# A new global step order for a two-layer cross-attention and mixture-of-experts kernel

## The chip, the cores and the metric

The kernel runs on the 8 cores of one Trainium2 chip. All cores run the same program on different rows: cores 0 to 3 serve batch 0, cores 4 to 7 batch 1. The metric is the device time in microseconds (us) of the slowest core.

A core has engines that run independent instruction queues, each strictly in order: TensorE (PE; its weight loads are shown apart as PEld), VectorE (DVE), ScalarE (ACT), GpSimd (POOL) and SyncE (SP), which issues all the DMAs here. They meet only at semaphores.

## What is computed

Two layers run one after the other on x (2 x 512 x 128). The context has 77 rows, there are 16 heads of width 8, and 8 experts of hidden width 512.

```
# layer 0
q  = ln(x);            x = x + mha(q, q)                # self-attention (sa)
qc = ln(x); kv = ln(ctx); x = x + mha(qc, kv)           # cross-attention (ca), query norm "caq"
h  = ln(x); x = x + sum over top-2 experts of gate * (gelu(h @ fc1) @ fc2)
# layer 1
x = ln1(x + causal_attention(x))
x = ln2(x + cross_attention(x, ctx))
x = ln3(x + sum over top-2 experts of gate * (gelu(x @ w1) @ w2))
```

## The kernel before

Each core computes layer 0 for all 512 rows of its batch, as two halves of 256, and layer 1 for its own 128 rows. The four attentions are numbered a = 0 (self, layer 0), 1 (cross, layer 0), 2 (causal self, layer 1) and 3 (cross, layer 1). One item is (a, half h, head pair-of-groups gp): 8 heads.

**The list.** A string `ORDER` names every step of the program once. `plan()` expands it, and each engine walks the whole list and emits, in that order, its own part of each step. So the list is the order of work on every engine at once, and an instruction that must wait holds everything behind it on its engine. Five or six kinds of step matter here:

- `norma`, `normb`, `normc`: statistics, a Newton root and the normalized rows, all on DVE; `turn` transposes the result on PE and ACT copies it out.
- `kproj`, `qproj`, `ckproj`, `vproj`, `cvproj`: projections. PE multiplies; for the first three ACT then writes a high part (L474) and DVE the rest (L890).
- `max a h gp m`: one 128x512 (a = 0), 128x256 (a = 2) or 128x308 (a = 1, 3) score product on PE (L632, L641 and L642, L646) into a bank, and one reduction on DVE (L933, L938) that frees the bank. An item of a = 0 or 2 has 16.
- `mcols`, `mt`: after an item's last max, two or three small DVE operations (L954, L955) put the maxima in columns; PE transposes them (L655), and DVE subtracts them into the queries (L964). Only then can the item's first `unit` run.
- `unit`: four score products on PE (L694; a = 2: L677, L678), then one exponential on ACT (L517) into one of 6 buffers P. `av`: 16 products on PE (L724) that consume two units. An item of a = 0 has 8 units and 4 av.
- `oev`, `otr`, `aturn`, `oproj`: output of an item to SBUF, transpose, division, transpose, projection, and the add onto `resid` (L987).
- `fc1` (PE, then gelu on ACT), `fc2` (PE, then a gated accumulation on DVE, L1061), `route`, `rsoft`, `rgate`, `gturn`, `gbias`: the experts.
- `resid`, `qzero`, `wsplit` and the second half of `ckproj` (L443, `kc_m`) run on POOL; `wsplit` makes the high and low parts of one layer-0 expert's fc1 weights, 8 in all (L454, L456). `wload`, `watt` and the first half of `wsplit` are DMA issues of SP.

**Banks.** All projections, transposes, maxima and fc2 results take turns in a ring of three PSUM banks, in list order: a step's PE part waits until the step three places earlier in the ring has been read. Units and fc1 share two larger buffers in turn. The av products of all items accumulate in one buffer, so the next item's first av waits for `oev`.

The first four projections go to the large buffers instead (`EARLY`). The masked copies of the keys, `k_m`, are made by DMA from `k_st` once both halves of a `kproj 0 gp` are there (L343 to L346).

Of the kernel before, what the change touches and what calls it, by code (L numbers as in the profile page):

```python
# [89 lines left out]
ORDER = """
    resid 0 0; resid 0 1; norma sa; normb sa; norma ctx; normc sa; turn sa; normb ctx; normc ctx; kproj 0 1 0;
    turn ctx; kproj 0 0 0; qproj 0 1 0; kproj 0 1 1; maskr; qproj 0 0 0; ckproj 0; vproj 0; kproj 0 0 1; qproj 0 0 1;
    qproj 0 1 1; max 0 0 1 *6; max 0 0 0 *16; max 0 0 1; mcols 0 0 0; max 0 0 1; mt 0 0 0; max 0 1 0 *2; unit 0 0 0;
    max 0 0 1 *2; unit 0 0 0; max 0 0 1 *2; unit 0 0 0; max 0 0 1; unit 0 0 0; max 0 1 0 *2; unit 0 0 0; max 0 1 0;
    max 0 0 1; av 0 0 0; max 0 0 1 *2; unit 0 0 0; max 0 1 0; mcols 0 0 1; unit 0 0 0; max 0 1 0 *2; av 0 0 0;
    mt 0 0 1; unit 0 0 0; max 0 1 0 *2; av 0 0 0; max 0 1 0; unit 0 0 1; max 0 1 1; max 0 1 0; unit 0 0 1; max 0 1 0;
    max 0 1 1; unit 0 0 1; max 0 1 0; av 0 0 0; max 0 1 0; oev 0 0 0; max 0 1 0; unit 0 0 1; max 0 1 1; unit 0 0 1;
    mcols 0 1 0; max 0 1 1; av 0 0 1; max 0 1 1 *2; unit 0 0 1; mt 0 1 0; max 0 1 1; unit 0 0 1; max 0 1 1;  # L100
    unit 0 0 1; max 0 1 1; av 0 0 1; max 0 1 1; unit 0 1 0 *2; max 0 1 1 *3; av 0 0 1; max 0 1 1; unit 0 1 0;
    max 0 1 1 *2; unit 0 1 0; otr 0 0 0; mcols 0 1 1; av 0 0 1; oev 0 0 1; unit 0 1 0 *2; wsplit; otr 0 0 1;
    av 0 1 0; aturn 0 0; mt 0 1 1; unit 0 1 0 *2; wsplit; oproj 0 0; norma caq 0; normb caq 0; wsplit *2; av 0 1 0;
    unit 0 1 1 *2; av 0 1 0; unit 0 1 1; av 0 1 0; oev 0 1 0; wsplit *2; unit 0 1 1; normc caq 0; turn caq 0;
    unit 0 1 1; otr 0 1 0; av 0 1 1; qproj 1 0 0; qproj 1 0 1; unit 0 1 1 *2; av 0 1 1; max 1 0 0 *2; wsplit *2;
    unit 0 1 1; qzero; max 1 0 0 *2; mcols 1 0 0; av 0 1 1; max 1 0 1 *2; av 0 1 1; oev 0 1 1; max 1 0 1 *2;
    otr 0 1 1; mt 1 0 0; resid 1 0; mcols 1 0 1; aturn 0 1; cvproj 0; mt 1 0 1; oproj 0 1; watt 2; unit 1 0 0 *2;
    unit 1 0 1; av 1 0 0; oev 1 0 0; unit 1 0 1; norma caq 1; normb caq 1; normc caq 1; turn caq 1; otr 1 0 0;
    qproj 1 1 0; qproj 1 1 1; av 1 0 1; oev 1 0 1; otr 1 0 1; max 1 1 1; max 1 1 0 *4; max 1 1 1; aturn 1 0;
    mcols 1 1 0; max 1 1 1 *2; mt 1 1 0; oproj 1 0; resid 1 1; mcols 1 1 1; norma moe 0; unit 1 1 0; mt 1 1 1;  # L110
    unit 1 1 0; unit 1 1 1 *2; av 1 1 0; oev 1 1 0; normb moe 0; normc moe 0; turn moe 0; turn ctx1; otr 1 1 0;
    av 1 1 1; oev 1 1 1; otr 1 1 1; route 0 0; fc1 0 0; rgate 0 0; aturn 1 1; fc1 0 0 *2; oproj 1 1; norma moe 1;
    gturn 0 0; fc2 0 0 *2; normb moe 1; normc moe 1; fc1 0 0 *2; fc2 0 0 *2; fc1 0 0 *2; turn moe 1; fc2 0 0; watt 3;
    fc2 0 0; fc1 0 0; fc1 0 1; route 0 1; gbias 0 0; fc2 0 0; rgate 0 1; fc1 0 1; fc2 0 0; fc1 0 1; wload; fc2 0 1;
    resid 2 0; turn x1 0; fc2 0 1; qproj 2 0 1; kproj 2 1 0; fc1 0 1; kproj 2 0 0; fc1 0 1; max 2 0 1; gturn 0 1;
    fc1 0 1; max 2 0 1; qproj 2 0 0; fc1 0 1; fc2 0 1 *3; max 2 0 0; fc2 0 1; max 2 0 0 *2; fc1 0 1; max 2 0 0;
    fc2 0 1 *2; gbias 0 1; wload; max 2 0 1; wload *3; max 2 0 1; turn x1 1; max 2 0 0 *2; kproj 2 0 1;
    max 2 0 0 *10; max 2 0 1; mcols 2 0 0; max 2 0 1; mt 2 0 0; kproj 2 1 1; max 2 0 1 *2; unit 2 0 0 *2;
    max 2 0 1 *6; wload *3; max 2 0 1 *2; mcols 2 0 1; cvproj 1; unit 2 0 0 *2; mt 2 0 1; vproj 2; ckproj 1;
    unit 2 0 1 *2; av 2 0 0; unit 2 0 1; av 2 0 0; oev 2 0 0; unit 2 0 1; av 2 0 1 *2; oev 2 0 1; otr 2 0 0;  # L120
    otr 2 0 1; aturn 2 0; oproj 2 0; norma ln1; normb ln1; normc ln1; resid 3 0; turn ln1; qproj 3 0 0; max 3 0 0 *2;
    mcols 3 0 0; mt 3 0 0; qproj 3 0 1; unit 3 0 0 *2; max 3 0 1 *2; mcols 3 0 1; av 3 0 0; oev 3 0 0; mt 3 0 1;
    unit 3 0 1 *2; av 3 0 1; oev 3 0 1; otr 3 0 0; otr 3 0 1; aturn 3 0; oproj 3 0; norma ln2; normb ln2; normc ln2;
    resid 4 0; turn ln2; route 1 0; rsoft 1 0; fc1 1 0 *2; rgate 1 0; fc1 1 0 *2; fc2 1 0 *2; fc1 1 0 *2; fc2 1 0;
    fc1 1 0; gturn 1 0; fc2 1 0 *2; gbias 1 0; fc1 1 0; fc2 1 0 *3; norma ln3; normb ln3; final
"""


def plan():
# [1038 lines left out]
```

## Time and profile before

| what | value |
|---|---|
| median of 3 runs | 270.37 us (269.63 to 270.69) |
| profiled execution, span of the slowest core | 268.9 us |
| spans of the 8 cores | 266.5 to 268.9 us |
| PE, DVE, ACT, POOL busy | 220.7, 170.0, 130.0, 44.7 us |
| mean granted TensorE clock of the slowest core | 0.891 |

The span runs from the first to the last instruction of the slowest core in the one profiled execution; the profile gives no other time for it. What lies around it (starting and ending a run) is in the runs' times: the median is 1.5 us above this span. Busy shares are means over stages that differ much: PE is close to busy throughout from about 48 to 188 us and waits in chains before and after.

### The profile page before, as it was taken

Reading aid. Unit: us, or ns where it says so; the run is one execution under the profiler, and the core shown is the slowest. Engines: PE = TensorE matmul, PEld = TensorE weight load, DVE = VectorE, ACT = ScalarE, POOL = GpSimd, SP = SyncE. Lnnn points to the kernel's source line nnn. Section 1 sums busy time; section 2 is a strip of 40 time slices with the busy share of each in tenths; the row PEclk is TensorE's granted clock in tenths of the full one; section 3 lists DMA queues with packets and bytes.
Section 4 is the critical chain, followed back from the end, with each engine's and each line's share of the span. In section 5 each row is a group of like instructions: output and inputs, shape, how many; then the busy total and the mean of one; then the engine's idle time right before and its main releaser. Section 6 shows DMA issues by size and latency. Waiting matters only on the chain. (4 is left out here: it accounts for less than half of the span.)

```text
span 268.9 us, 4677 instructions; the slowest of 8 cores (266.5 to 268.9 us)
## 1 busy us (share of the span) xinstructions
PE 220.7 (82%) x1691; PEld 177.0 (66%) x1691; DVE 170.0 (63%) x520; ACT 130.0 (48%) x245; POOL 44.7 (17%) x67
## 2 busy tenths in 40 slices
...
DMA packets 7390, 14.26 MB, mean 53 GB/s; under 512 B 883, under 2 KB 1736, under 8 KB 7368
## 3 DMA queue, kind: packets, MB, share of 16 engines
...
## 5 line engine op out<-in xcount | busy, mean ns | idle before, releaser
L517 ACT ACTIVATE P<-ps_sc 128x1024 f32<-128x1024 f32 (+2 forms) x46 | 43.6, 986 | 36.5 <-PE ps_sc L694 36.3
L933 DVE TENSOR_REDUCE m_raw<-ps_ring 128x1 f32<-128x512 f32 (+1 forms) x96 | 52.0, 594 | 5.2 <-PE ps_ring L632 2.7
L527 ACT ACTIVATE P<-ps_sc,cols 128x256 f32<-128x256 f32 (+1 forms) x96 | 33.7, 449 | 22.8 <-PE ps_sc L796 19.4
L809 PE MATMUL ps_ring<-w,P 128*128 128x128 f32 x320 | 38.2, 275 | 0.0
L809 PEld LDWEIGHTS ps_ring<-w,P 128*128 128x128 f32 x320 | 36.9, 192 | 0.2
L632 PE MATMUL ps_ring<-k_m,q 128*128 128x512 f32 x64 | 28.9, 547 | 2.1 <-DMA k_m<-k_st 1.6
L1061 DVE SCALAR_TENSOR_TENSOR x<-ps_ring,comb,x 128x128 f32<-128x128 f32 x39 | 12.2, 347 | 28.9 <-PE ps_ring L809 27.4
L474 ACT ACTIVATE hi_part<-ps_ring,cols 128x256 fp32r<-128x256 f32 (+2 forms) x40 | 18.0, 524 | 20.5 <-PE ps_ring L581 10.0
L632 PEld LDWEIGHTS ps_ring<-k_m,q 128*128 128x128 f32 x64 | 13.7, 226 | 12.4 <-DVE m_raw L933 7.4
L724 PE MATMUL ps_o<-P,v_aug 128*32 128x256 f32 (+1 forms) x384 | 21.5, 349 | 0.2 <-ACT P L517 0.2
L694 PE MATMUL ps_sc<-q,k_m 128*128 128x256 f32 x128 | 21.2, 295 | 0.0
L694 PEld LDWEIGHTS ps_sc<-q,k_m 128*128 128x128 f32 x128 | 18.6, 194 | 3.7 <-ACT P L517 1.1
L794 PE MATMUL ps_sc<-mT_hi,w_hi 128*128 128x256 f32 x64 | 19.2, 301 | 0.1
L443 POOL TENSOR_SCALAR kc_m<-kc,cols 128x312 fp32r<-128x312 f32 x8 | 8.4, 1066 | 64.0 <-DVE kc L890 64.0
L796 PE MATMUL ps_sc<-mT_hi,w_lo 128*128 128x256 f32 x64 | 18.1, 283 | 0.0
L795 PE MATMUL ps_sc<-mT_lo,w_hi 128*128 128x256 f32 x64 | 18.0, 282 | 0.0
L554 PE MATMUL ps_o<-ident 128*128 128x128 f32 x40 | 6.8, 351 | 11.4 <-DVE ident_r L828 11.4
L724 PEld LDWEIGHTS ps_o<-P,v_aug 128*32 128x32 f32 x384 | 9.9, 109 | 7.5 <-issue 2.5
L554 PEld LDWEIGHTS ps_o<-ident 128*128 128x128 f32 x40 | 6.6, 264 | 11.4 <-DVE ident_r L828 11.4
L890 DVE SCALAR_TENSOR_TENSOR q<-ps_ring,cols,hi_part 128x256 fp32r<-128x256 f32 (+1 forms) x18 | 7.3, 449 | 10.4 <-ACT hi_part L474 10.0
L641 PE MATMUL ps_ring<-mask_r,ident_r 128*128 128x256 f32 x32 | 11.6, 379 | 2.4 <-DVE k_m L890 2.4
L890 DVE SCALAR_TENSOR_TENSOR k_m<-ps_ring,cols,hi_part 32x128 fp32r<-32x128 f32 (+1 forms) x24 | 9.1, 392 | 6.1 <-ACT hi_part L474 5.2
...
## 6 DMA issues: line engine op xcount, KB each, us to landing
...
```

Of the source, the lines that this page charges most:

```text
L474: ins = act.activation(hi_part[i % HI_PARTS][:, c:c + w], bank[:, c:c + w], ACT.Identity, bias=col(bias + low[0]), scale=col(low[1]))
L517: act.activation(P[t % PRING][0:p, :, 0:w], ps_sc[t % 2][0:p, :, 0:w], ACT.Exp, scale=float(HD) ** -0.5, **hidden_keys).then_inc(wide_done, 1)
L527: ins = act.activation(dst, src, ACT.Gelu, bias=col(COL_B1 + (L * E + e) * NC + c))
L632: pe.matmul(bank[:, :], q[a][:, 2 * gp + g, q0 + t * 128:q0 + (t + 1) * 128], k_m[:, 2 * gp + g, j, :], start=True, stop=True).then_inc(ba ...
L694: ins = pe.matmul(sc[0:p, jj, i * nq:(i + 1) * nq], keys, q[a][:, g, qs], start=True, stop=True)
L724: ins = pe.matmul(ps_o[R * j:R * (j + 1), 0:nq], vals, pr, start=g == 0 and kb == 0, stop=g == 1 and kb == last)
L794: pe.matmul(dst, w_hi[e][:, m], mT_hi[:, n], start=True, stop=False)
L795: pe.matmul(dst, w_hi[e][:, m], mT_lo[:, n], start=False, stop=False)
L796: ins = pe.matmul(dst, w_lo[e][:, m], mT_hi[:, n], start=False, stop=True)
L809: ins = pe.matmul(bank[:, i * 128:(i + 1) * 128], hidden(P[t % PRING], L, c)[:, i * 128:(i + 1) * 128], w, start=c == 0, stop=c == NC - 1)
L890: return dve.scalar_tensor_tensor(dst, bank[r, c:c + w], cols[r, bias:bias + 1], hi_part[i % HI_PARTS][r, c:c + w].bitcast(f32), ALU.add, ...
L933: dve.tensor_reduce(m_raw[i % 2][:, t, g, j:j + 1], bank[:, 0:S if a == 0 else S // HALVES], AX.X, ALU.max).then_inc(bank_done, 1)
```

## The change

The string `ORDER` is written anew from the first to the last step. It holds the same 406 steps; only their places differ. The list of items, written by hand before, is now derived from the order of the first av of each item; it comes out the same.

```
-ITEMS = [(0, 0, 0), (0, 0, 1), (0, 1, 0), (0, 1, 1), (1, 0, 0), (1, 0, 1), (1, 1, 0), (1, 1, 1),
-         (2, 0, 0), (2, 0, 1), (3, 0, 0), (3, 0, 1)]
-ITEM = {it: i for i, it in enumerate(ITEMS)}
...
-    qproj 0 1 1; max 0 0 1 *6; max 0 0 0 *16; max 0 0 1; mcols 0 0 0; max 0 0 1; mt 0 0 0; max 0 1 0 *2; unit 0 0 0;
...
+    normc ctx; qproj 0 1 0; qproj 0 0 0; qproj 0 1 1; kproj 0 1 1; qproj 0 0 1; max 0 0 0 *16; mcols 0 0 0; vproj 0;
+    turn ctx; mt 0 0 0; max 0 0 1 *2; unit 0 0 0; max 0 0 1; unit 0 0 0; wsplit; max 0 1 0; resid 0 0; max 0 0 1 *2;
...
+ITEMS = [s[1:4] for s in PLAN if s[0] == "av" and s[4] == 0]
+ITEM = {it: i for i, it in enumerate(ITEMS)}
```

Since two lines more stand above `build`, a line Ln of before is L(n+2) in the changed kernel.

DVE, from the last projections to the first item's maxima in the queries. `m_raw` are raw maxima, `kc` the context keys, `v_aug` the values. Before:

```order
L890 SCALAR_TENSOR_TENSOR kc<-ps_ring,cols,hi_part 128x78 x4
L924 TENSOR_TENSOR v_aug<-ps_ring,rows 128x4x4x8 x4
L890 SCALAR_TENSOR_TENSOR k_st<-ps_sc,cols,hi_part 128x256 x2
L890 SCALAR_TENSOR_TENSOR q<-ps_ring,cols,hi_part 128x256 x4
L933 TENSOR_REDUCE m_raw<-ps_ring 128x1 x23
L954 TENSOR_SCALAR m_cols<-m_raw 128x16
L955 SCALAR_TENSOR_TENSOR m_cols<-m_raw,m_cols 128x16
L933 TENSOR_REDUCE m_raw<-ps_ring 128x1
L964 TENSOR_TENSOR q<-ps_ring,q 128x2x256
```

The same place on DVE, with the change:

```order
L892 SCALAR_TENSOR_TENSOR k_st<-ps_ring,cols,hi_part 128x256 x2
L892 SCALAR_TENSOR_TENSOR q<-ps_ring,cols,hi_part 128x256 x2
L935 TENSOR_REDUCE m_raw<-ps_ring 128x1 x16
L956 TENSOR_SCALAR m_cols<-m_raw 128x16
L957 SCALAR_TENSOR_TENSOR m_cols<-m_raw,m_cols 128x16
L926 TENSOR_TENSOR v_aug<-ps_ring,rows 128x4x4x8 x4
L966 TENSOR_TENSOR q<-ps_ring,q 128x2x256
```

Eight of the 24 maxima and the context keys have left; the values stand behind the maxima instead of ahead of them.

POOL, from the context keys of layer 0 to the low part of the expert inputs. Before:

```order
L443 TENSOR_SCALAR kc_m<-kc,cols 128x4x78 x4
L454 CAST w_hi<-w_raw 128x512
L456 TENSOR_TENSOR w_lo<-w_raw,w_hi 128x512
...
L454 CAST w_hi<-w_raw 128x512
L456 TENSOR_TENSOR w_lo<-w_raw,w_hi 128x512
L436 MEMSET k_m 128x4x512
L418 TENSOR_TENSOR res<-x,rows 128x256 x2
L448 TENSOR_TENSOR mT_lo<-mT,mT_hi 128x256 x2
```

The same place on POOL, with the change; five splits stand ahead of these rows:

```order
L445 TENSOR_SCALAR kc_m<-kc,cols 128x4x78 x4
L420 TENSOR_TENSOR res<-x,rows 128x256
L456 CAST w_hi<-w_raw 128x512
L458 TENSOR_TENSOR w_lo<-w_raw,w_hi 128x512
L438 MEMSET k_m 128x4x512
L420 TENSOR_TENSOR res<-x,rows 128x256
L456 CAST w_hi<-w_raw 128x512
L458 TENSOR_TENSOR w_lo<-w_raw,w_hi 128x512
L456 CAST w_hi<-w_raw 128x512
L458 TENSOR_TENSOR w_lo<-w_raw,w_hi 128x512
L420 TENSOR_TENSOR res<-x,rows 128x256
```

Before, all eight splits (two of them shown) stood ahead of the clearing of `k_m` (`qzero`); now two stand behind it.

DVE, in the second half of the layer-0 experts, where the first projections of layer 1 begin: the rows of 32x128 write the queries of one `qproj 2`, those of 128x256 the keys, and `x` is the accumulation of fc2. Before:

```order
L1061 SCALAR_TENSOR_TENSOR x<-ps_ring,comb,x 128x128 x6
L890 SCALAR_TENSOR_TENSOR k_m<-ps_ring,cols,hi_part 32x128 x8
L890 SCALAR_TENSOR_TENSOR k_m<-ps_ring,cols,hi_part 128x256 x4
L933 TENSOR_REDUCE m_raw<-ps_ring 128x1 x2
L890 SCALAR_TENSOR_TENSOR k_m<-ps_ring,cols,hi_part 32x128 x8
L1061 SCALAR_TENSOR_TENSOR x<-ps_ring,comb,x 128x128 x6
```

With the change:

```order
L1063 SCALAR_TENSOR_TENSOR x<-ps_ring,comb,x 128x128 x6
L892 SCALAR_TENSOR_TENSOR k_m<-ps_ring,cols,hi_part 32x128 x8
L892 SCALAR_TENSOR_TENSOR k_m<-ps_ring,cols,hi_part 128x256 x2
L892 SCALAR_TENSOR_TENSOR k_m<-ps_ring,cols,hi_part 32x128 x8
L892 SCALAR_TENSOR_TENSOR k_m<-ps_ring,cols,hi_part 128x256 x2
L935 TENSOR_REDUCE m_raw<-ps_ring 128x1
L1063 SCALAR_TENSOR_TENSOR x<-ps_ring,comb,x 128x128 x2
```

The second set of queries has moved ahead of the first maximum, which reads it.

## Rows read from the trace of the kernel before

**Rows 1.** Windows: stretch, length, busy us (instructions) per engine, granted clock, DMA.

```profile
40.00:50.00 10.00, 8.12 (x21) 4.84 (x21) 9.11 (x16) 0.51 (x1) 6.13 (x7) 0.50 0.62 176
60.00:70.00 10.00, 10.00 (x91) 6.93 (x90) 9.09 (x17) 6.41 (x8) 0.00 (x0) 1.00 0.00 0
```

**Rows 2.** Timeline to the first unit: start, duration, instruction [idle before it <-releaser].

```profile
12.89 1.42 POOL L418 TENSOR_TENSOR res<-x,rows 128x256 f32<-128x256 f32 x2
...
15.94 0.29 DVE L855 BATCH_NORM_STATS2 stats<-ctx_x 77x6 f32<-77x128 f32 x1
...
25.91 6.21 SPq L346 DMA_DIRECT2D k_m<-k_st  x8
...
30.78 1.02 PE L632 MATMUL ps_ring<-k_m,q 128*128 128x512 f32 x3 [1.58 <-DMA k_m<-k_st]
31.28 13.91 DVE L933 TENSOR_REDUCE m_raw<-ps_ring 128x1 f32<-128x512 f32 x23
...
47.49 0.69 DVE L964 TENSOR_TENSOR q<-ps_ring,q 128x512 fp32r<-128x512 f32 x1 [0.31 <-PE ps_ring L655]
...
48.23 1.22 PE L694 MATMUL ps_sc<-q,k_m 128*128 128x256 f32 x4
```

**Rows 3.** Timeline of PE while maxima and units are mixed, and the last unit.

```profile
63.16 0.74 PE L632 MATMUL ps_ring<-k_m,q 128*128 128x512 f32 x2
63.74 0.63 PE L694 MATMUL ps_sc<-q,k_m 128*128 128x256 f32 x4
64.22 0.39 PE L632 MATMUL ps_ring<-k_m,q 128*128 128x512 f32 x1
64.54 1.07 PE L724 MATMUL ps_o<-P,v_aug 128*32 128x256 f32 x16
...
95.16 0.64 PE L694 MATMUL ps_sc<-q,k_m 128*128 128x256 f32 x4
```

**Rows 4.** Timeline of POOL and DVE: a split, the clearing of k_m, the later add.

```profile
56.51 0.61 POOL L454 CAST w_hi<-w_raw 128x512 fp32r<-128x512 f32 x1
...
57.20 1.28 POOL L456 TENSOR_TENSOR w_lo<-w_raw,w_hi 128x512 fp32r<-128x512 f32 x1
...
57.42 1.09 DVE L954 TENSOR_SCALAR m_cols<-m_raw 128x16 fp32r<-128x16 f32 x1
...
95.92 1.81 POOL L436 MEMSET k_m<- 128x2048 f32 x1 [37.45 <-PE ps_sc L694]
...
102.77 0.41 DVE L987 TENSOR_TENSOR x<-ps_ring,res 128x256 f32<-128x256 f32 x1
```

**Rows 5.** Timeline of PE and DVE around the two query projections of layer 1.

```profile
163.01 0.61 PE L592 MATMUL ps_ring<-hT,watt 128*128 128x128 f32 x4
...
168.50 0.36 PE L641 MATMUL ps_ring<-mask_r,ident_r 128*128 128x256 f32 x1 [0.29 <-DVE k_m L890]
...
164.55 3.79 DVE L890 SCALAR_TENSOR_TENSOR k_m<-ps_ring,cols,hi_part 32x128 fp32r<-32x128 f32 x10 [0.73 <-issue]
...
173.00 2.88 DVE L890 SCALAR_TENSOR_TENSOR k_m<-ps_ring,cols,hi_part 32x128 fp32r<-32x128 f32 x8 [1.69 <-ACT hi_part L474]
```

**Rows 6.** Timeline of DVE and POOL in the layer-1 self-attention.

```profile
191.52 4.45 DVE L933 TENSOR_REDUCE m_raw<-ps_ring 128x1 f32<-128x256 f32 x11
...
200.07 0.88 DVE L890 SCALAR_TENSOR_TENSOR k_m<-ps_ring,cols,hi_part 128x256 fp32r<-128x256 f32 x2 [1.24 <-ACT hi_part L474]
...
207.41 0.88 DVE L924 TENSOR_TENSOR v_aug<-ps_ring,rows 128x128 f32<-128x128 f32 x4
...
210.14 4.20 POOL L443 TENSOR_SCALAR kc_m<-kc,cols 128x312 fp32r<-128x312 f32 x4 [51.01 <-DVE kc L890]
```

**Rows 7.** Timeline of the layer-1 cross-attention: second item's maxima, last av.

```profile
230.63 0.86 DVE L938 TENSOR_REDUCE m_raw<-ps_ring 128x4 f32<-128x308 f32 x2 [0.74 <-PE ps_ring L646]
...
235.17 1.08 PE L724 MATMUL ps_o<-P,vc_aug 77*32 77x128 f32 x16 [0.77 <-ACT P L517]
```

**Rows 8.** Timeline of PE in the layer-1 experts: the longest wait for ACT.

```profile
253.40 2.16 PE L798 MATMUL ps_sc<-mT,w 128*128 128x128 f32 x16 [1.06 <-ACT P L527]
```

More of the change, by code:

```diff
@@ L98 @@
[L98 to L122, printed above, removed]
@@ L123 @@
[L123 to L125 removed]
+    norma sa; normb sa; normc sa; norma ctx; turn sa; normb ctx; kproj 0 0 0; maskr; kproj 0 1 0; kproj 0 0 1;
+    normc ctx; qproj 0 1 0; qproj 0 0 0; qproj 0 1 1; kproj 0 1 1; qproj 0 0 1; max 0 0 0 *16; mcols 0 0 0; vproj 0;
@@ new lines @@
+    unit 0 1 1 *2; otr 0 1 0; qproj 1 0 1; unit 0 1 1; qproj 1 0 0; av 0 1 1; unit 0 1 1; max 1 0 1; resid 1 0;
+    unit 0 1 1; av 0 1 1; max 1 0 1; wsplit; unit 0 1 1; max 1 0 0 *2; unit 0 1 1; max 1 0 0; max 1 0 1; av 0 1 1;
+    max 1 0 0; qzero; av 0 1 1; mcols 1 0 0; max 1 0 1; mt 1 0 0; oev 0 1 1; resid 0 1; otr 0 1 1; mcols 1 0 1;
+    cvproj 0; aturn 0 1; mt 1 0 1; oproj 0 1; unit 1 0 0 *2; unit 1 0 1; norma caq 1; normb caq 1; av 1 0 0;
+    normc caq 1; oev 1 0 0; turn caq 1; otr 1 0 0; unit 1 0 1; qproj 1 1 0; qproj 1 1 1; av 1 0 1; oev 1 0 1;
@@ new lines @@
+    max 1 1 0; wsplit; otr 1 0 1; wsplit; max 1 1 0 *3; max 1 1 1; mcols 1 1 0; watt 2; aturn 1 0; max 1 1 1 *2;
+    resid 1 1; mt 1 1 0; max 1 1 1; oproj 1 0; unit 1 1 0; mcols 1 1 1; norma moe 0; mt 1 1 1; unit 1 1 0;
+    normb moe 0; unit 1 1 1 *2; normc moe 0; av 1 1 0; oev 1 1 0; turn moe 0; av 1 1 1; oev 1 1 1; otr 1 1 0;
+    otr 1 1 1; fc1 0 0; route 0 0; aturn 1 1; fc1 0 0 *2; oproj 1 1; norma moe 1; rgate 0 0; fc2 0 0; normb moe 1;
+    fc2 0 0; normc moe 1; fc1 0 0; gturn 0 0; fc2 0 0; fc1 0 0 *2; turn moe 1; fc2 0 0; fc1 0 0; gbias 0 0; fc1 0 0;
```

26 lines of the change are left out of this document (22 added, 4 removed).

## The prediction

> **What bounds the kernel now.** I read the windows first: where is PE without a gap, and at which clock? Then the timelines of the stretches in which it is not. Up to the first unit at 48.23 PE is idle or held back: 24 maxima run at DVE's pace (13.91 / 23 = 0.605 us each [rows 2]) while PE is granted half its clock, 0.50 in 40 to 50 us, which is 1.2 GHz [rows 1]. From there to the last unit of the layer-0 self-attention, 95.16 [rows 3], PE starts one group right behind the other: two maxima 63.16 to 63.74, so 0.29 each, four unit products 63.74 to 64.22, 0.48, one max 0.32, one av 1.07. In 60 to 70 us PE is busy for 10.00 of 10, but DVE also for 9.09 [rows 1]. So two engines are near full there, and I take PE as the bound. After a chain of waits (96 to 126) PE is again without a gap through the layer-0 experts; its only wait that matters for this change is 0.29 at 168.50 [rows 5]. From 188 on the kernel is a chain: DVE maxima [rows 6], then one item after the other [rows 7], and experts in which PE waits 1.06 for ACT [rows 8].
>
> The list holds the same 406 steps, so no engine's total changes. What can change is when PE waits. I work against the span, 268.9; the median of the runs lies 1.5 above it, and I carry this over.
>
> **1. The first unit comes earlier: 6.6 us gained.** The key moves now wait for the first and third projection instead of the first and fourth, so they are issued one projection earlier (two DVE operations of about 0.48, as in the 0.88 of [rows 6]: 0.95). The projections themselves start earlier: the two `resid` additions no longer run on POOL during the first norm (1.42), and the context statistics (0.29 and a little) stand behind it; between 0 and 1.9, I take 1.5. From issue to first max stays 30.78 - 25.91 = 4.9. The maxima so start 2.4 earlier, and 16 instead of 23 stand ahead of `mcols`: 7 x 0.605 = 4.2. A max that stood between `mcols` and `mt` also goes, but `vproj` comes there: its PE part of about 2 us at half clock delays `mt`, its DVE additions (0.88) run beside that; against the 2.4 us that before lie between the last of the 23 reductions (45.2) and the subtraction at 47.49 this is no change. Sum 6.6, so the subtraction at about 41 and the first unit near 41.6. Bounds 4.2 (no earlier start) to 7.5.
>
> **2. That time is owed to PE later: 3.9 us lost.** Eight maxima move behind the first unit: 8 x 0.29 = 2.3. `ckproj 0` (8 rows of 78 columns, about 1.0) and one small transpose (0.2) move in too, and two more maxima of the cross-attention come ahead of the last unit (0.5). As PE is the bound, the stretch grows from 95.16 - 48.23 = 46.9 to 50.8. Further, `kc_m` on POOL (4.20 [rows 6]) now begins only after `ckproj`, and the first cross-attention max comes about 4 us later on PE: 0 to 1, I take 0.5 as a new wait. Last unit at about 41.6 + 51.3 = 92.9: 2.2 gained so far.
>
> **3. POOL in the way of DVE: 1.3 lost.** A small DVE operation on SBUF alone waits for the end of the POOL instruction that runs: L954 took 1.09, ending at 58.51, and the split's subtraction ended at 58.48 [rows 4]. Before, all eight splits lay under the maxima, whose reductions from PSUM show no such wait. Now two splits (0.61 + 1.28 = 1.9 each) follow the clearing of `k_m` (1.81) and a `resid` (0.7). POOL is then taken for 6.35 us from the point where the clearing starts, instead of 2.55; the second `mcols` of the cross-attention, due 5.3 after it, waits 1.1. Behind it on DVE are `cvproj`, `mt 1 0 1` and the add of `oproj 0 1`, on PE the product of `oproj 0 1` itself; 102.77 - 95.92 = 6.85 becomes about 7.95, and the next norm, the queries of the second half and all else hang on that add. 0.2 more for a unit that now stands behind a transpose. Bounds 0 and 3.8 (both splits in full).
>
> **4. Layer-0 experts: 3.3 lost.** PE has no gaps here, so each of 4 maxima moved in from later costs its products, about 0.25: 1.0. And `qproj 2 0 0` and `qproj 2 0 1` both stand ahead of the first max, which needs the second. Before: the projection ends on PE at 163.46, DVE writes its 8 parts and the first keys from 164.55 to 168.34, and PE comes to the max at 168.21, a wait of 0.29. Now PE has 0.45 more to do and comes at 168.66 on the same scale; DVE needs 2.88 more, 164.55 + 3.79 + 2.88 = 171.2 [rows 5]. PE stands 2.6, that is 2.3 more than before. Queued behind the max are fc2, fc1 and, through fc1, ACT. Nothing hides it; before, the second set of writes (173.00) lay under fc2 products. Bounds 1.0 (the wait hidden) to 4.
>
> **5. Layer-1 self-attention: 1.2 gained.** Behind the last half's transpose DVE has 20 maxima instead of 24: 4 x 4.45 / 11 = 1.6. Both `kproj` come together, which removes the 1.24 wait for ACT at 200.07. `vproj 2` (0.88) now stands ahead of the second `mt`. So 2.0. Against it `ckproj 1` moves to the end of the attention: its 4.20 on POOL then reaches about 1.9 into the norm `ln1`, whose operations are small ones on SBUF; 0 to 1.9, I take 0.8 [rows 6]. Bounds 0 and 2.9.
>
> **6. Layer-1 cross-attention: 1.35 gained.** Both query projections go first, so the second item's maxima, 230.63 before, follow the first item's directly. The first item's reductions end about 0.5 later, the second item's subtraction comes about 2.8 earlier. But `cvproj 1` (0.45 at half clock) now stands between, and the second av waits for the `oev` of the first in any case: last av at about 233.8 instead of 235.17 [rows 7]. Bounds 0 and 2.8.
>
> **7. Layer-1 experts: 0.4 gained.** The gate's exponential, with its two table loads on ACT, stands behind four fc1 instead of two; PE has fc2 0 and 1 to do meanwhile, so the wait of 1.06 [rows 8] goes, but the last fc2 products still follow each other on PE. 0 to 1.06.
>
> `wload`, `watt` and the DMA half of `wsplit` move in the list but not in time: SP runs through its own steps and waits only for buffers.
>
> **Sum:** 6.6 - 3.9 - 0.5 - 1.3 - 3.3 + 1.2 + 1.35 + 0.4 = 0.55 us. Span 268.35, median 269.8.
>
> **Rivals.**
>
> *A, PE is not the bound in the mixed stretch* (faster). Then the 3.9 us of term 2 are not all owed. DVE has from the first to the fourth `mt` about 46 maxima x 0.605 + 3 x 0.69 + 4 for the rest = 34, PE by the rates above about 36.5 with the same start; were the DVE sum the bound, and PE's overlaps better than its starts show, term 2 costs about 0.6 instead of 3.9: 266.5. For it speaks DVE at 9.09, against it that PE's groups start without a gap [rows 1, 3]. The Trainium skill, "Perfetto Trace Analysis", section Identifying the Most-Contended Engine, says that busy matmul time is no measure of how near TensorE is to its limit, and that the busy share of weight loads is a better one; that is 6.93 of 10 here, so by that rule this rival decides, and the time would be its 266.5.
>
> *B, the waits of PE and DVE add up in the mixed stretch* (slower). With both near full, a max that finds its bank not yet read stops PE, and the units behind it too. Now 46 maxima are mixed in instead of 38. If each loses 0.08 us beyond the sums, 3.7 are lost: 273.5. It makes the kernel slower than before by over 0.5% from 0.04 us per max on. For it: maxima of the mixed stretch come in twos and threes while the ring has three banks; against it: before, 38 lost about 2 us in all.
>
> *C, POOL costs nothing* (faster): DVE's operations slip between POOL's, as the second of the two in [rows 4] may. Terms 3 and 5 then lose 1.9 less: 267.9.
>
> **Chances.** Forecast (268.2 to 271.4) 0.42, of it 0.34 within 0.5%, 0.06 faster, 0.02 slower. A 0.20, C 0.16 (0.02 of it within 0.5%), B 0.22. A difference of 0.5%, 269.0 to 271.7, is about what a measurement of this kernel can tell from none. Faster 0.40, same 0.36, slower 0.24. Range 265.0 to 273.4: it leaves out the lower part of A (about 0.08) and the upper half of B (about 0.11).
>
> **What would show it.** First unit at 41 to 42.5 and last unit of the self-attention at 92 to 94 (A: 90; B: over 95). Two small DVE operations of over 0.5 us beside a split near 95 to 100. A PE wait for `k_m` of 2 to 3 us at the first 128x256 max. No DVE wait for ACT between the layer-1 maxima. The last av of the cross-attention 1 to 1.5 nearer to its norm. I am wrong if the mixed stretch is over 53 us or under 49, or if that PE wait is missing.

## The result and the profile after

The changed kernel takes 264.5 us (median; lowest 263.79) beside 270.23 for the kernel before: ratio 0.9775, 95% interval 0.9751 to 0.98, so 2.25% faster. One of its four runs, 283.34, with a granted clock of 0.77 to 0.82 on the cores 4 to 7, was a slow one and is left out of the ratio. The forecast was "no change", 0.55 us gained, 269.8, and its range ended at 265.0. By these medians 5.7 us were gained, and the time lies 0.5 us below the range.

The next table has, for nine points of the list, how long each stretch took from the start of one instruction to the start of the next: the median over the eight cores of each profiled execution. Medians don't add exactly: the gains add to 6.03, while the median end moved from 265.38 to 259.43, by 5.95.

| stretch | before | after | gain | forecast |
|---|---|---|---|---|
| start to first max | 31.24 | 29.40 | +1.84 | +2.4 |
| to first unit | 17.14 | 13.29 | +3.85 | +4.2 |
| to last unit of `a = 0` | 46.73 | 48.60 | -1.87 | -4.4 |
| to add of `oproj 0 1` | 7.61 | 8.60 | -0.99 | -1.3 |
| to first fc1 | 23.04 | 22.00 | +1.04 | 0 |
| to `gbias 0 1` | 60.83 | 63.34 | -2.51 | -3.3 |
| to add of `a = 2` | 30.01 | 28.72 | +1.29 | +1.2 |
| to add of `a = 3` | 22.04 | 19.46 | +2.58 | +1.35 |
| to last operation | 26.95 | 26.15 | +0.80 | +0.4 |

The page's first part for the changed kernel (busy us, share of the span, instructions) and two of its cores:

```profile
PE 216.7 (82%) x1691; PEld 176.7 (67%) x1691; DVE 168.1 (64%) x520; ACT 130.1 (49%) x245; POOL 44.6 (17%) x67
```

```profile
core 5: 263.0 us, clock 0.908
core 6: 255.7 us, clock 0.898
```

The engines do the same work. Seven cores lie between 260.4 and 263.0; core 6 is 5 us ahead, which an experiment below explains. The rows that follow are core 5's. Its windows answer to [rows 1]:

```profile
40.00:50.00 10.00, 8.63 (x52) 6.54 (x52) 8.91 (x17) 4.40 (x5) 6.65 (x7) 0.81 0.59 192
...
60.00:70.00 10.00, 10.00 (x92) 6.96 (x92) 9.62 (x20) 6.86 (x8) 0.00 (x0) 1.00 0.00 0
```

In 40 to 50 us there are now 52 matmuls instead of 21: the units have begun, and the granted clock is 0.81 instead of 0.50. In 60 to 70 PE is at 10.00 of 10 as before. Core 5's timeline, up to the first unit, answers to [rows 2]:

```profile
1.49 9.88 DVE L830 CAST ident_r<-ident 128x128 fp32r<-128x128 f32 x1 [1.49 <-POOL ident L386]
...
11.42 7.12 PE L556 MATMUL ps_o<-ident 128*128 128x128 f32 x40 [11.42 <-DVE ident_r L830]
...
15.04 1.11 DVE L881 TENSOR_SCALAR xhat<-x,mv,rstd 128x128 f32<-128x128 f32 x4
...
18.38 0.60 PE L550 MATMUL ps_ring<-ident,xhat 128*128 128x128 f32 x4
...
24.98 6.12 SPq L348 DMA_DIRECT2D k_m<-k_st  x8
...
30.04 9.66 DVE L935 TENSOR_REDUCE m_raw<-ps_ring 128x1 f32<-128x512 f32 x16 [0.15 <-PE ps_ring L634]
...
39.69 1.26 POOL L458 TENSOR_TENSOR w_lo<-w_raw,w_hi 128x512 fp32r<-128x512 f32 x1
39.80 1.20 DVE L956 TENSOR_SCALAR m_cols<-m_raw 128x16 fp32r<-128x16 f32 x1
41.02 0.61 POOL L456 CAST w_hi<-w_raw 128x512 fp32r<-128x512 f32 x1
41.03 0.64 DVE L957 SCALAR_TENSOR_TENSOR m_cols<-m_raw,m_cols 128x16 fp32r<-128x16 f32 x1
...
43.12 0.74 PE L696 MATMUL ps_sc<-q,k_m 128*128 128x256 f32 x4
```

The first 16 reductions run in one piece, as foreseen (9.66 / 16 = 0.604), and the keys are issued 0.93 earlier (25.91 to 24.98). But the first transpose starts at 18.38, although its input is ready at 16.15: PE is still in its 40 warm-up products, which end at about 18.5 and which could not start before 11.42. And both `m_cols` operations end within 0.05 us of the end of a POOL instruction (40.95 and 41.00, 41.63 and 41.67).

The later stretches of core 5, answering to [rows 3 to 7]:

```profile
92.88 0.64 PE L696 MATMUL ps_sc<-q,k_m 128*128 128x256 f32 x4
...
98.80 1.18 DVE L957 SCALAR_TENSOR_TENSOR m_cols<-m_raw,m_cols 128x16 fp32r<-128x16 f32 x1
...
101.29 0.41 DVE L989 TENSOR_TENSOR x<-ps_ring,res 128x256 f32<-128x256 f32 x1
...
166.78 1.13 PE L583 MATMUL ps_ring<-hT,watt 128*128 128x256 f32 x4 [1.13 <-DVE k_m L892]
...
170.52 0.36 PE L643 MATMUL ps_ring<-mask_r,ident_r 128*128 128x256 f32 x1 [1.19 <-issue]
...
193.16 3.15 DVE L935 TENSOR_REDUCE m_raw<-ps_ring 128x1 f32<-128x256 f32 x9
...
213.17 4.19 POOL L445 TENSOR_SCALAR kc_m<-kc,cols 128x312 fp32r<-128x312 f32 x4 [57.96 <-DVE kc L892]
215.52 0.29 DVE L857 BATCH_NORM_STATS2 stats<-x 128x6 f32<-128x128 f32 x1
...
224.30 0.86 DVE L940 TENSOR_REDUCE m_raw<-ps_ring 128x4 f32<-128x308 f32 x2
...
230.04 1.08 PE L726 MATMUL ps_o<-P,vc_aug 77*32 77x128 f32 x16 [0.44 <-ACT o_sb L537]
```

PE waits 1.13 and 1.19 where the two query projections stand together, 2.3 in all where 2.6 was forecast; the second comes when the second set of queries is written, though the profile puts it down to issue. The last av of the cross-attention starts 14.85 us after the add before it (215.19); before it was 17.61.

### The profile page after: what moved, and what is told of

Read it like the earlier page. It is cut to its first block and busy times, and to the rows that moved or that the text cites. A ratio compares the mean times of both kernels' runs of the same rounds, so it can differ in the third digit from the quotient of the medians.

```text
span 263.0 us, 4679 instructions; the slowest of 8 cores (255.7 to 263.0 us)
## 1 busy us (share of the span) xinstructions
PE 216.7 (82%) x1691; PEld 176.7 (67%) x1691; DVE 168.1 (64%) x520; ACT 130.1 (49%) x245; POOL 44.6 (17%) x67
## 5 line engine op out<-in xcount | busy, mean ns | idle before, releaser
L634 PE MATMUL ps_ring<-k_m,q 128*128 128x512 f32 x64 | 27.6, 520 | 2.7 <-DMA k_m<-k_st 2.4
L634 PEld LDWEIGHTS ps_ring<-k_m,q 128*128 128x128 f32 x64 | 13.1, 217 | 11.7 <-issue 6.1
L696 PEld LDWEIGHTS ps_sc<-q,k_m 128*128 128x128 f32 x128 | 19.4, 198 | 2.1 <-ACT P L519 0.4
L643 PE MATMUL ps_ring<-mask_r,ident_r 128*128 128x256 f32 x32 | 10.3, 346 | 3.7 <-DVE k_m L892 1.3
L796 PEld LDWEIGHTS ps_sc<-mT_hi,w_hi 128*128 128x128 f32 x64 | 12.1, 189 | 0.5 <-issue 0.3
```

What stands on the lines that cost most here:

```text
L634: pe.matmul(bank[:, :], q[a][:, 2 * gp + g, q0 + t * 128:q0 + (t + 1) * 128], k_m[:, 2 * gp + g, j, :], start=True, stop=True).then_inc(ba ...
L696: ins = pe.matmul(sc[0:p, jj, i * nq:(i + 1) * nq], keys, q[a][:, g, qs], start=True, stop=True)
L796: pe.matmul(dst, w_hi[e][:, m], mT_hi[:, n], start=True, stop=False)
```

## The experiments

Ratios are against the kernel before, on the same chip; its medians there were 270.2 to 271.9. Times within a kernel are medians over its cores, as in the table.

### What a max costs in the mixed stretch

First, the old list with only the 16 maxima of the first item ahead of its `mcols`; the other seven follow among the units:

```
- qproj 0 1 1; max 0 0 1 *6; max 0 0 0 *16; max 0 0 1; mcols 0 0 0; max 0 0 1; mt 0 0 0; max 0 1 0 *2;
+ qproj 0 1 1; max 0 0 0 *16; mcols 0 0 0; mt 0 0 0; max 0 0 1 *3;
```

> The kernel before (270.2) with one part of the change: only the first item's 16 maxima, and not 24, stand ahead of its `mcols`; the other 8 are spread over the mixed stretch, two ahead of the second `mcols`, four ahead of the third, two ahead of the fourth. Projections, splits and everything from the last maximum of the layer-0 self-attention on keep their places. Theory (PE bounds the mixed stretch): the first unit comes about 4.5 earlier, 8 x 0.29 = 2.3 are owed to PE, and 2.2 stay: 268.0 (267.6 to 268.6). Rival A, DVE bounds the stretch: the last subtraction of the self-attention stays where it is, and so does the time: 269.9 to 270.4. A third case, neither engine is full and the maxima slip in for nothing: 265.7.

Ratio 1.0108 (1.0082 to 1.0134). None of the expectations came out, for a reason in the list: the old list projects the first item's keys last, so the first max moved from 31.24 to 33.80 and waits for the key moves:

```profile
34.20 9.51 PE L632 MATMUL ps_ring<-k_m,q 128*128 128x512 f32 x16 [4.94 <-DMA k_m<-k_st]
```

The next kernel mends that: it also swaps the `gp` of the early projections, so that the first item's keys come first.

```
- kproj 0 1 0; turn ctx; kproj 0 0 0; qproj 0 1 0; kproj 0 1 1; maskr; qproj 0 0 0; ... kproj 0 0 1;
+ kproj 0 0 0; turn ctx; kproj 0 1 0; qproj 0 0 0; kproj 0 0 1; maskr; qproj 0 1 0; ... kproj 0 1 1;
```

> The kernel before with the 16 own maxima ahead of the first `mcols` (the other 8 mixed in) as in own16, and also with the first item's keys first: the labels of the two groups of heads are swapped in the ten first projections. In own16 the first maximum came at 33.80 instead of 31.24 (medians of the cores), since the keys of the first item were projected last. Theory: the two edits belong together; the first maximum comes back to 30.8 to 31.3, the first unit to 44.5 to 45.2 (before 48.27), the stretch of maxima and units stays at the 49.8 of own16 (before 46.73), and the time ends 0.2 to 0.5 % under the kernel before: ratio 0.995 to 0.998. Rival A of the prediction (DVE bounds the stretch): the last unit of the self-attention stays at 95.2 and the ratio is 1.000 or above. Third: PE's debt is smaller, stretch under 49 as in the changed kernel: ratio under 0.994.

Ratio 0.9997 (0.9965 to 1.0029). The first unit came 3.5 earlier (44.77), the stretch to the last unit grew by 3.4 (50.12), and nothing was left. That is 0.42 per max moved, more than the 0.29 of the prediction. The view of the line of the maxima tells what was added: the idle time of the weight loads ahead of them, by who ended it (us, times). First the kernel before, then this one:

```profile
  DVE m_raw L933: 0.4, 2
```

```profile
  DVE m_raw L933: 2.8, 9
```

Now 2.4 us more are waits for a reduction on DVE, which is the mechanism of rival B. The remaining 1.0 is 0.12 per max. One way out would be to spread the maxima, two at a time and no threes:

```
- max 0 0 1 *3; unit 0 0 0; max 0 0 1 *3; unit 0 0 0; max 0 0 1 *2; unit 0 0 0; max 0 0 1; unit 0 0 0;
+ max 0 0 1 *2; unit 0 0 0; max 0 0 1 *2; unit 0 0 0; max 0 0 1 *2; unit 0 0 0; max 0 0 1 *2; unit 0 0 0;
```

> own16_keys with the mixed maxima in pairs instead of threes (but for one three that the kernel before has too); everything else the same. Theory: in own16_keys the eight extra maxima cost PE 3.4 us instead of 8 x 0.29 = 2.3, because the third max of a run finds its bank unread by DVE; in pairs the stretch from the first unit to the last falls from 50.1 to 49.0 (48.7 to 49.3), ratio to the kernel before 0.995 to 0.998. Rival: the runs make no difference and DVE sets the pace: stretch 49.9 to 50.3, ratio 0.999 to 1.002.

Ratio 1.0054 (1.0023 to 1.0085), stretch 50.47, and the waits grew:

```profile
  DVE m_raw L933: 3.3, 11
```

```profile
45.79 6.15 DVE L933 TENSOR_REDUCE m_raw<-ps_ring 128x1 f32<-128x512 f32 x10 [0.55 <-PE ps_ring L632]
```

DVE reduces ten in a row at 0.615 each; in this list it sets the pace after the first unit, in threes as in pairs. The last of these kernels goes the other way, from the changed list: eight maxima of the second item move back ahead of the first `mcols`, and those behind move up.

```
- max 0 0 0 *16; mcols 0 0 0; vproj 0;
+ max 0 0 0 *16; max 0 0 1 *8; mcols 0 0 0; vproj 0;
```

> The changed kernel with eight of its mixed maxima put back ahead of the first `mcols` (24 instead of 16 there), the rest of the list unchanged. Theory (PE bounds the mixed stretch and a max costs it 0.29): the first unit comes 8 x 0.605 = 4.8 later, the stretch to the last unit of the self-attention (48.6 with the change, median of the cores) falls by 2.3 to 46.3, and the kernel is 2.3 to 2.7 us slower than the changed one: ratio to the kernel before 0.985 to 0.989. Rival A (DVE bounds the stretch): the stretch falls by all of 4.8, to 43.8, and the ratio stays at 0.976 to 0.980. Rival B (waits add up, each mixed max costs PE 0.42 as in own16_keys): the stretch falls by 3.4 to 45.2, ratio 0.981 to 0.984.

Its two times that count, 268.07 and 269.99 beside 270.18, are too few for an interval; the trace says more. The first unit is at 46.76, 4.3 later, and the stretch 47.85, only 0.75 shorter, less than each of the three expectations. The end moved by 3.2. Part of the 0.75 is the clock, which differs by core. Here is the stretch from the first unit to the last: the changed kernel on cores 2 and 7, then this one on cores 2 and 4 (the granted clock is the last figure but two).

```profile
42.61:91.21 48.60, 48.60 (x442) 35.00 (x442) 41.02 (x94) 34.08 (x45) 11.10 (x12) 1.00 0.13 44
```

```profile
42.41:92.05 49.64, 49.64 (x442) 36.16 (x442) 41.11 (x94) 34.18 (x45) 10.55 (x11) 0.97 0.10 34
```

```profile
46.74:94.08 47.34, 47.17 (x434) 33.55 (x435) 36.94 (x86) 33.97 (x45) 8.04 (x8) 1.00 0.06 21
```

```profile
46.96:95.25 48.29, 48.13 (x436) 34.99 (x436) 36.97 (x86) 34.17 (x45) 8.64 (x9) 0.97 0.07 23
```

In the changed kernel five cores have the clock back at 1.00 by the first unit, and their stretch takes 48.5 to 48.6; three have it at 0.50 for 3.0 to 3.4 us near the start, a mean of 0.97, and take 49.6 to 49.8. With the eight maxima put back four cores are at 1.00, with 47.3 to 47.4, three at 0.97, with 48.3 to 48.5, and one at 0.95, with 49.3. At the same clock the eight maxima so cost 1.2 to 1.4 us, about 0.15 each. In the changed list the waits for reductions are small whether the eight are in the stretch or not. The same view, for the changed kernel on core 1 and for this one:

```profile
  DVE m_raw L935: 0.9, 4
```

```profile
  DVE m_raw L935: 0.2, 1
```

So a max among the units costs about 0.15 in the new list, not 0.29, and in the old list 0.42, of which some 0.3 are a wait for DVE. Which feature of the new list keeps DVE out of the way wasn't tried.

### The two query projections of layer 1

The changed list with `qproj 2 0 0` apart from `qproj 2 0 1` again, behind the fourth max:

```
- qproj 2 0 0; kproj 2 1 0; qproj 2 0 1; fc1 0 1; kproj 2 0 0; fc1 0 1; max 2 0 1; fc2 0 1; fc1 0 1; gturn 0 1; max 2 0 0;
+ qproj 2 0 1; kproj 2 1 0; fc1 0 1; kproj 2 0 0; fc1 0 1; max 2 0 1; fc2 0 1; fc1 0 1; gturn 0 1; max 2 0 1; qproj 2 0 0;
```

> The changed kernel (264.5) with one edit in the layer-0 experts: `qproj 2 0 0` stands behind the fourth `max 2 0 1` again, and the first maxima are those of the item that `qproj 2 0 1` serves; the counts of maxima stay. Theory (term 4 of the prediction): PE's two waits at this place, 1.13 us for a bank and 1.19 us for the queries, are the price of the two projections standing together; they fall to about the 0.3 of before and nothing else becomes late: 262.5 (262.2 to 263.0). Rival: PE then waits at the next place for the same DVE writes (2.88 us for the second set), and the time stays within 0.4 of 264.5.

Ratio 0.9796 (0.9753 to 0.9839), stretch 63.95 instead of 63.34: no gain. The long wait at the first max is gone, but two others took its place. PE's timeline:

```profile
165.77 0.36 PE L643 MATMUL ps_ring<-mask_r,ident_r 128*128 128x256 f32 x1 [0.29 <-DVE k_m L892]
...
171.34 2.05 PE L811 MATMUL ps_ring<-w,P 128*128 128x128 f32 x16 [0.98 <-ACT combT L504]
...
175.00 0.39 PE L643 MATMUL ps_ring<-mask_r,ident_r 128*128 128x256 f32 x1 [1.37 <-DVE k_m L892]
```

A projection needs ACT and then eight DVE operations before its ring bank is free, and the steps right behind it run into that. With a whole fc2 and fc1 between it and the next step of the ring:

```
- max 2 0 1; fc2 0 1; fc1 0 1; gturn 0 1; max 2 0 1; qproj 2 0 0; fc2 0 1; max 2 0 1 *2;
+ max 2 0 1; qproj 2 0 0; fc2 0 1; fc1 0 1; max 2 0 1; gturn 0 1; max 2 0 1; fc2 0 1; max 2 0 1;
```

> The changed kernel with the second query projection of layer 1 (`qproj 2 0 0`) put so that a whole fc2 and a whole fc1 stand between it and the next step that needs its bank. Before, the stretch from the first fc1 to the second `gbias` takes 60.83 us (median of the cores), with the change 63.34, and in the run with the projections apart but without that distance (q2_apart) 63.95, its waits of PE being 0.98 and 1.37 for banks. Theory: PE waits where a bank of the ring still holds a projection whose 8 small writes take DVE 2.88 us; with about 4.7 us of PE work in between no such wait is left: stretch 61.0 to 61.6, time 0.7 to 0.9 % under that of the changed kernel, a ratio to the kernel before of 0.969 to 0.972. Rival: the stretch is longer with the change for its order of fc1, fc2 and gates, not for the projections: stretch over 62.8, ratio 0.975 to 0.980.

Ratio 0.9685 (0.9625 to 0.9746). PE's waits fall to 0.29, 0.42 and 0.26, 1.35 less than the 2.32 of the changed kernel, but the stretch is 62.59, only 0.75 shorter. The rest of the ratio lies in later stages, in which the edit changes nothing and the clock fell less; only the 0.75 counts.

### Layer 1: keys, POOL and the second queries

The changed list with `kproj 2 1 1` back behind `mt 2 0 0`:

```
- kproj 2 0 1; kproj 2 1 1; max 2 0 0 *8; max 2 0 1; mcols 2 0 0; max 2 0 1 *2; mt 2 0 0; max 2 0 1 *3;
+ kproj 2 0 1; max 2 0 0 *8; max 2 0 1; mcols 2 0 0; mt 2 0 0; kproj 2 1 1; max 2 0 1 *5;
```

> The changed kernel (264.5) with `kproj 2 1 1` back behind `mt 2 0 0`, as before. Theory: in the two traces the maxima of this stretch take 0.35 us each in the changed kernel at granted clock 1.00 and 0.405 in the kernel before at 0.50, so the gain of the stretch is in part the clock, and the clock fell after PE had stood 2.07 us for the keys. Apart, DVE waits again about 1.2 for ACT behind the first subtraction, PE stands longer ahead of the first maximum, and the granted clock falls again in the maxima: 265.8 to 266.6, with a granted clock of 0.50 somewhere between 192 and 201. Rival (the clock has nothing to do with it, only the wait and the 0.88 of the keys move): 264.9 to 265.7 at granted clock 1.00.

Ratio 0.9884 (0.9845 to 0.9922): 3.0 us lost against the changed kernel's ratio, more than either side expected. From the first `mt` of the layer to the second it takes 10.79 instead of 6.80, in part because two maxima now stand behind the first `mt`. The kernel before, whose `kproj 2 1 1` stands behind that `mt` too, takes 7.94: the maxima that follow there wait 0.65, and not for these keys (core 0). So the 3.0 is more than the change can have gained by this move. The row that shows the wait, then windows of the same kernel on another core:

```profile
201.09 0.55 PE L643 MATMUL ps_ring<-mask_r,ident_r 128*128 128x256 f32 x1 [2.18 <-DVE k_m L892]
```

```profile
194.00:196.00 2.00, 2.00 (x11) 2.00 (x11) 1.92 (x6) 0.00 (x0) 0.00 (x0) 0.50 0.00 0
...
200.00:202.00 2.00, 0.91 (x4) 0.94 (x5) 0.97 (x3) 1.27 (x1) 0.00 (x0) 0.50 0.00 0
```

The clock is granted at 0.50, 1.2 GHz, though PE is full at 194; so it is on all eight cores for some part of 192 to 208. In the changed kernel four cores go from `mt` to `mt` at 1.00 or nearly so (6.10), and four drop to half for about 3 us (7.49 to 7.65). At 1.00 the reductions take 0.35 each (3.15 / 9 at 193.16, above) instead of the 0.405 of [rows 6], which come from the one core of the kernel before that drops to half there; its other seven keep 1.00 from `mt` to `mt`. So against this undoing the move saves a wait of PE and, on half of the cores, the half clock; against the kernel before it saves no half clock. Nor does a wait alone bring the clock down: in the kernel before PE stands 2.06 on core 0 and 2.07 on core 1 for the first keys, and core 0 stays at 1.00 while core 1 falls to 0.50 for 6.8 us.

Next, the masked context keys on POOL, for which 0.8 was charged in term 5. This kernel makes them start exactly with the norm:

```
  wait_done(pool, s)
+ if L == 1:
+     wait_written(pool, ("oproj", 2, 0))
```

> The changed kernel; the four POOL instructions that write `kc_m` of layer 1 (tensor by per-partition scalar, 128x312, 1.05 us each) wait until PE has written `oproj 2 0`, so that all 4.2 us of them lie beside the norm ln1 of DVE. In the changed kernel that norm takes 3.1 us from the add (215.19) to the end of the normalized rows (218.31), as long as without POOL beside it. Theory: this form of POOL instruction does not hold DVE's small operations; the norm stays at 3.1 us and the time within 0.2 % of the changed kernel (ratio to the kernel before 0.975 to 0.980). Rival, the prediction's term 5 and term 3: any running POOL instruction holds a small DVE operation on SBUF to its own end; the norm becomes 4 to 6 us and the time 0.4 to 1 % longer than the changed kernel's (0.981 to 0.988).

Ratio 0.9781 (0.9736 to 0.9826). With 4.19 us of POOL beside it the norm took 3.4; it takes 3.1 in the kernel before, and 3.1 to 3.3 on the cores of the changed kernel. The same edit, with each product written by POOL as tensor by tensor instead of tensor by column:

```
- pool.tensor_scalar(kc_m[L][:, :, j, :], kc[L]..., col(COL_HEAD + j), None,
+ pool.tensor_tensor(kc_m[L][:, :, j, :], kc[L]..., col(COL_HEAD + j)...to_broadcast([128, NG, SP]),
```

> As kcm_ts, with the same four products written as products of two tensors (the per-partition factor as a broadcast operand), the form of the weight splits' second half. Theory: this form does hold DVE's small operations to its end, as at the first `mcols` of the changed kernel (1.20 and 0.64 instead of 0.18 and 0.19): the norm ln1 becomes 4.5 to 6.5 us and the time 0.5 to 1.2 % longer than the changed kernel's (ratio 0.982 to 0.990). Rival: it is only the size of the transfer that counts (128x512 there, 128x312 here), and the norm stays at 3.1 us, as in kcm_ts.

Ratio 0.9833 (0.9783 to 0.9883); the norm took 3.73, so the norm accounts for only 0.3 us of this. The same DVE operation of the norm in the one kernel and in the other:

```profile
214.95 4.19 POOL L447 TENSOR_SCALAR kc_m<-kc,cols 128x312 fp32r<-128x312 f32 x4 [61.42 <-PE ps_ring L749]
...
216.34 0.18 DVE L880 SCALAR_TENSOR_TENSOR rstd<-rstd 128x1 f32<-128x1 f32 x1
```

```profile
216.04 2.70 POOL L448 TENSOR_TENSOR kc_m<-kc,cols 128x312 fp32r<-128x312 f32 x4 [61.38 <-PE ps_ring L754]
...
217.46 0.63 DVE L885 SCALAR_TENSOR_TENSOR rstd<-rstd 128x1 f32<-128x1 f32 x1
```

With the same size of transfer, the form of the POOL instruction decides: beside the first, DVE's operation takes 0.18, beside the second 0.63. The direction was expected, but a far larger size. Beside the first form only the last operation of the norm, the normalized rows of 128x128, is slower, 0.58 instead of 0.35. The Trainium skill, "SBUF — State Buffer", section Who interferes with whom, says that a DVE instruction with two inputs in SBUF contends with a GpSimd instruction that reads SBUF. The trace agrees for the tensor-by-tensor form and disagrees for the tensor-by-column form, which reads SBUF as well: beside it the operation with two inputs took 0.18, and 0.16 without it.

Last, the changed list with `qproj 3 0 1` back behind `mt 3 0 0`:

```
- qproj 3 0 0; qproj 3 0 1; max 3 0 0 *2; mcols 3 0 0; max 3 0 1 *2; mt 3 0 0;
+ qproj 3 0 0; max 3 0 0 *2; mcols 3 0 0; mt 3 0 0; qproj 3 0 1; max 3 0 1 *2;
```

> The changed kernel (264.5) with `qproj 3 0 1` back behind `mt 3 0 0`, so that the second item's maxima wait for a projection of their own again; the place of `cvproj 1` and the order of units and av stay. Theory: this one move carries the whole 2.76 us by which the stretch from the add of a=2 to the add of a=3 is shorter (22.04 before, 19.28 now), and neither `cvproj 1` nor the wait of the second av costs anything: 266.9 to 267.5. The prediction's own price (gain 1.35, the rest taken back by `cvproj 1` and the second av): 265.7 to 266.1. Rival: the gain lies in the order of the units and the av: under 265.0.

Ratio 0.9867 (0.984 to 0.9895): the stretch between the two adds is 23.11 instead of 19.46. This one move is all of term 6, and more: without it the rest of the new order takes 1.1 longer here than the old order, 22.04.

### The start

The changed kernel with half of the warm-up products:

```
- WARM_UP = 20
+ WARM_UP = 10
```

> The changed kernel with 20 instead of 40 products of the identity with itself at the start of PE (they are not used by the result). In the changed kernel these products run from 11.42 to 18.54, the normalized rows are done at 16.15, and the first transpose starts at 18.38. Theory: taking the two additions off POOL's way did make the norm end 1.4 earlier, but these products became late instead, and that is why term 1's earlier start of 1.5 is missing: with half of them the first transpose starts at about 16.3, and the first maximum, the first unit and the end all come 1.9 to 2.1 earlier: ratio to the kernel before 0.969 to 0.971. Rival: PE idles ahead of the transpose, the granted clock of the projections falls to 0.50, and half or more of the 2 us is given back: ratio 0.973 to 0.978.

Ratio 0.9732 (0.9678 to 0.9787). The first max comes 1.84 earlier (27.55), the end 1.87 (257.56). So PE's warm-up was what was late next, and the gain passes through to the end. (The ratio alone lies in the rival's range, and its interval overlaps that of the changed kernel; the trace carries this.) Next, POOL's first split waits for the first `mcols`:

```
  raw = w_raw[e % RAW]
+ if e == 0:
+     pool.wait_ge(mcols_ready, ORD["mcols", 0, 0, 0] + 1)
```

> The changed kernel with one wait added: POOL begins the first weight split only when the first `mcols` is written. In the changed kernel the two small operations of that `mcols` take 1.20 and 0.64 us instead of 0.18 and 0.19, each ending with a POOL instruction of a split or a `resid` addition. Theory: POOL's instructions hold these two back; without them `mcols` is 1.4 earlier, and since the value projection then is the next thing in the way (PE 40.6, its additions 0.87), the first unit and the end come about 1.0 earlier: ratio to the kernel before 0.973 to 0.9745. Rival: the splits, now 4 us later, meet the second `mcols` and the time stays: 0.977 or more.

Ratio 0.9735 (0.968 to 0.9791). The two `m_cols` operations take 0.18 and 0.19 instead of 1.20 and 0.64, and the stretch from first max to first unit 12.67 instead of 13.29, so 0.6 are gained. The end comes 1.0 earlier, but here three cores, in the changed kernel one, had the early start that is shown next:

```profile
39.56 0.18 DVE L958 TENSOR_SCALAR m_cols<-m_raw 128x16 fp32r<-128x16 f32 x1
```

On the row at the top of the timeline after, DVE's first cast lasts 9.88, while POOL clears memory; the warm-up waits for it. On core 6, the one that ends 5 us ahead, it lasts 3.53; in the other kernels with these clearings so it does on none to four of the cores. So the next kernel takes POOL's clearings away from it: ACT clears `k_m`, and POOL's others wait for the first two norms.

```
- for g in range(NG):
-     pool.memset(k_m[:, g, :, :].bitcast(f32), 0.0).then_inc(zeros_ready, 1)
+ pool.wait_ge(xhat_ready, ORD["normc", "ctx"] + 1)
...
+ act.wait_ge(ident_ready, 1)
+ for g in range(NG):
+     act.activation(k_m[:, g]..., zeros, ACT.Identity, bias=0.0, scale=0.0).then_inc(zeros_ready, 1)
```

> The changed kernel with its start rearranged: `k_m` is cleared by ACT (four scalings of the identity by zero) instead of POOL, and POOL's other clearings wait until both first norms are normalized. In both kernels DVE's first cast takes 9.88 us (1.49 to 11.37), until POOL's clearings are over; on one core of the changed kernel's profile it took 3.53, and that core ended 6.0 us ahead of the median of the others. Theory: POOL's clearings hold DVE and, behind it, PE's first products and the norm; with POOL silent the first transpose starts at 9 to 10 instead of 18.4, the first maximum, the first unit and the end come 7 to 9 us earlier on every core: ratio to the kernel before 0.944 to 0.952. Rival: the weights of the first projections or ACT's clearing (about 2 us each, ahead of its first other work) are late next, and only 3 to 5 us come: 0.959 to 0.967.

Ratio 0.9472 (0.9414 to 0.953):

```profile
1.50 0.23 DVE L834 CAST ident_r<-ident 128x128 fp32r<-128x128 f32 x1 [1.50 <-POOL ident L386]
2.01 7.31 ACT L466 ACTIVATE k_m<-ident 128x2048 fp32r<-128x2048 f32 x4
...
8.49 0.66 PE L554 MATMUL ps_ring<-ident,xhat 128*128 128x128 f32 x4
```

The cast takes 0.23, the first transpose starts at 8.49 instead of 18.38, the first max at 20.01 instead of 29.39, and the end is 9.3 earlier. All eight cores end within 251.2 to 253.8. Then this one, the later split and the far `qproj 2 0 0` together:

> The changed kernel with the edits of start_fix, q2_far and split_late together. Theory: they lie in different stretches, with PE or a chain as the bound after each, so their gains add: 0.5 to 0.9 % of q2_far and 0.4 % of split_late on top of start_fix: ratio to the kernel before 0.932 to 0.943. Rival: with the start earlier, the splits and the second `mcols` meet again, or the granted clock takes back what the experts gain: not under start_fix by more than 0.3 %.

Ratio 0.9378 (0.9328 to 0.9427): 6.2% below the kernel before, and the fastest of all.

## Why the prediction was wrong

**1. First unit, 6.6 forecast, 5.7 measured.** The 16 maxima and the earlier keys did what was said. Of the earlier start (1.5 taken) the norm gave 1.4 on DVE, but hardly anything on PE: the warm-up products were late next (the kernel with ten shows it). And the first `mcols` ran into two splits, 0.6 (the later split shows it), where the prediction looked for such collisions only at 95 to 100 us. On three cores of the kernel before, too, one operation of that `mcols` takes 1.2 to 1.3 us.

**2. The time owed later, 3.9 + 0.5 forecast, 1.9 measured. This is the step that failed**, by 2.5 of the 5.5 us between forecast and gain; the stretch of 48.60 lies under the 49 that the prediction had named as the sign of being wrong. Three things were in it.

- The price of a max. "As PE is the bound" turned the spacing of starts, 0.29, into the price. In the list in question eight maxima cost 1.2 at the same clock, 0.15 each: 1.1 less. PE at 10.00 of 10 wasn't PE at its limit, as rival A had it (266.5; the chance given was 0.20). The Trainium skill, "Perfetto Trace Analysis", section Identifying the Most-Contended Engine, judges TensorE by the busy share of the weight loads and by the work done against the peak, and not by busy matmul time. The trace of this list agrees: the weight loads were busy 6.93 of 10 before and 6.96 now, and maxima still went in at half the price. In the old list the same move costs 3.4, most of it as waits for DVE: rival B's mechanism is real, but it was small here.
- The clock, which the sum left out. In the kernel before all eight cores begin the units at 0.50 (a mean of 0.95 to 0.98 over the stretch); in the changed one only three have it near the start. Those three need 49.7, which is 3.0 more than the 46.73 of before; the other five need 48.6. So 1.1 of what looked like a smaller debt is the clock.
- The 0.5 for a wait on `kc_m`, which wasn't there.

These add to 2.7, about the 2.5. What paces the stretch now, with 46 maxima in it, is open.

**3. POOL before the cross-attention, 1.3 forecast, 1.0 measured.** As said; 98.80 has the `m_cols` of 1.18, which ends with a split. No run takes these two splits away. On the cores at 1.00 the loss is 0.8 (8.41).

**Between 3 and 4** 1.0 us was gained, in the second half's cross-attention and its way to the experts, for which the prediction had nothing. No run takes it apart.

**4. Layer-0 experts, 3.3 forecast, 2.5 measured.** The PE wait came, as two of 1.13 and 1.19, in place of 0.29. But setting the projections apart gains 0.75 at best, for 1.35 less waiting, so a wait taken away here is in part made up of others. The four maxima, priced at 1.0, stayed in every run, so that price wasn't tried.

**5. Layer-1 self-attention, 1.2 forecast, 1.3 measured.** The number hides two errors. The 0.8 charged to `kc_m` on POOL was wrong, since that form of instruction holds the norm by 0.2 to 0.3. And the clock was not in the sum: where it stayed at 1.00 the stretch fell from 29.6 (four cores) to 27.7 (one core), by 1.9, near the 2.0 ahead of that charge; on six of the eight cores of the changed kernel it falls for some 3 us and takes part of this back.

**6. Layer-1 cross-attention, 1.35 forecast, 2.6 measured.** The upper bound of 2.8 was nearly reached; it was cut for `cvproj 1` and for the wait of the second av, and that av waited only 0.44 for its `o_sb` (230.04). Undoing the move costs 3.7, so something in the rest of the new order costs 1.1; no run says what.

**7. Layer-1 experts, 0.4 forecast, 0.8 measured,** within its bounds.

The errors of terms 2, 4 and 6 have one direction: a loss was charged where work was added beside a busy engine, and a gain cut where an obstacle could be named. Together they make 4.5 us of the 5.5, 1.1 of it the clock. Rival C, that POOL costs nothing, was nearly right for term 5 and wrong for term 3.
